# Causal attention and a quantised feed-forward layer on one core: fewer and larger transfers, affine work between the exps, middle batches written out

## The chip, the cores and the metric

The kernel runs on one core of a Trainium2 chip. The metric is the device time of one execution in microseconds (us). Before the change it is 1541.97 us, the median of three runs (1540.56 to 1542.16). The engines are TensorE (PE in the rows, its weight loads PEld), VectorE (DVE), ScalarE (ACT), GpSimd (POOL) and SyncE (SP), which issues transfers.

## The reference, cut to what matters

```
x = x + attn(layernorm(x))          # x: 8 batches x 1024 rows x 256
x = x + ffn(layernorm(x))
attn: q, k, v = x Wq', x Wk', x Wv'; 16 heads of 16; RoPE on q and k (pairs of even and odd columns)
      softmax(mask(q k') / 4) v, causal; then Wo'
ffn:  rows of x and columns of rhs rounded to int8 by their largest absolute value;
      product of the integers, times both scales
```

All is float32. The kernel cuts q and k into three bfloat16 parts each, whose products together stand for the float32 product.

## The kernel before, in words

A batch is 1024 rows; a **group** is four heads, so a batch has four groups. The three bfloat16 parts of q and k of a group lie in a **stack**: 96 partitions (six blocks of 16, `Q_PARTS` and `K_PARTS` say which part is in which block), four heads, 1024 columns. One matmul of 128x128 weights and up to 512 columns then gives scores. Rows 96 and 97 of the stack of q hold the negated row maxima, and of the stack of k ones; rows 98 to 127 are zero.

A group takes twelve **steps** (`COMBOS`: a half of the queries and a block of 128 keys). A batch so has 48 steps, numbered 0 to 47 by `at`. In a step, for each of the four heads, PE makes the scores of the next step (L544) into a ring of three banks, ACT takes the exp of this step's (L708), POOL masks the diagonal block (L1132), and PE adds the values of the step before (L561). Between them PE runs the **max pass** of a group ahead: matmuls (L576 for the mask, L579) into three other banks, from which DVE takes the row maxima (L834). `FILLS_AT` says how many such fills a step has; from step `AHEAD` of a group on they belong to the group after next, and after step `AHEAD - 1` DVE negates the maxima (L841 to L847), PE transposes them (`mx`, L609), ACT copies and issues them into the stack (L743, L748).

All else hangs in the steps by tables. `SIDE` places PE's other products, which share one bank (`side_bank`): transposes of the next batch's normalised rows (`xt`), its projections (`qk`, `v`), and of the last batch's the output projection (`wo`), transposes of the rounded rows (`tq`) and the integer product (`ff`). `VECTOR_SIDE` and `SCALAR_SIDE` place DVE's and ACT's part: on ACT `norm`, `rows` and `quant` are affine passes over rows (L754, L764, L772, L775). POOL does RoPE by `ROPE_AT`. SP's program is a list in `run`, and each entry waits for its semaphore before the next is looked at: `store_parts` writes parts to HBM, `load_stack` gathers a group's stack from there in 16 transfers, `move_out` takes a group's output to `attn` and its sums to HBM in five, `load_sums`, `spread_recips` bring the sums back, and after DVE's reciprocal spread them over partitions in eight transfers.

Before the first batch stands a prologue and after the last an end. Batch 0 (`FIRST`) and batch 7 (`LAST`) are written out; batches 1 to 6 are a loop (`Fori`) on each engine, whose semaphore targets and addresses come from registers.

## Time and profile before

| | us |
|---|---|
| median of three runs | 1541.97 |
| the profiled execution | 1541.68 |
| its span, first to last instruction | 1539.2 |
| PE matmuls busy | 1243.8 |
| DVE busy | 997.8 |
| ACT busy | 894.1 |
| POOL busy | 795.2 |

The mean granted TensorE clock is 0.953 of full speed. The chain of work that ended last is 48% PE, 11% issue, 11% DVE, 9% ACT, 7% SP's issues, 6% transfers and 5% POOL. No engine is busy throughout, and each step couples four of them, so that the waits of PE, and what ended them, say more than busy shares.

### The profile page before, as it was taken

Reading aid. Unit: us, or ns where it says so; the run is one execution under the profiler, and the core shown is the slowest. Engines: PE = TensorE matmul, PEld = TensorE weight load, DVE = VectorE, ACT = ScalarE, POOL = GpSimd, SP = SyncE. Lnnn points to the kernel's source line nnn. Section 1 sums busy time; section 2 is a strip of 40 time slices with the busy share of each in tenths; the row PEclk is TensorE's granted clock in tenths of the full one; section 3 lists DMA queues with packets and bytes.
Section 4 is the critical chain, followed back from the end, with each engine's and each line's share of the span. In section 5 each row is a group of like instructions: output and inputs, shape, how many; then the busy total and the mean of one; then the engine's idle time right before and its main releaser. Section 6 shows DMA issues by size and latency. Waiting matters only on the chain.

```text
span 1539.2 us, 30193 instructions
## 1 busy us (share of the span) xinstructions
PE 1243.8 (81%) x7925; PEld 544.5 (35%) x8064; DVE 997.8 (65%) x1960; ACT 894.1 (58%) x1985; POOL 795.2 (52%) x822
## 2 busy tenths in 40 slices
PE   4369998898888888888887988888888988989754
PEld 2123333343433334343333433333343433434212
DVE  6477665767666766767666676576757686677604
ACT  2107665757556675666656575575755666666743
POOL 3682828374561928447291654718375381921212
PEclk9789999999999999999999999999999999999986
DMA  3356273634527164551735346271554527261121
GB/s 129 86 111 94 66 114 94 120 78 79 115 82 140 46 105 103 100 115 51 123 102 103 90 74 120 79 136 52 93 108 96 110 60 130 74 130 16 38 56 50
DMA packets 108310, 141.28 MB, mean 92 GB/s; under 512 B 18160, under 2 KB 70640, under 8 KB 108144
## 3 DMA queue, kind: packets, MB, share of 16 engines
q1 hardware_dynamic: 105072, 138.73, 43.1%
q8 instruction: 80, 1.31, 0.4%
q10 hardware_dynamic: 3072, 0.53, 0.2%
q14 instruction: 86, 0.70, 0.2%
HBM read 78.38 MB, written 34.60 MB: 73 GB/s over the span
## 4 chain that ended last, share of the span: by engine, by line
PE 48%; issue 11%; DVE 11%; ACT 9%; SPq 7%; DMA 6%; POOL 5%; ACTq 2%; DVEq 0%; POOLq 0%
PE o_bank L561 12%; PE scores L544 11%; PE max_bank L579 9%; PE side_bank L598 6%; DVE maxima L834 4%; ACT probs L708 4%; SPq L388 4%; PE side_bank L613 4%; PE side_bank L603 3%; DMA stack_q<-no_max 3%; PE max_bank L576 3%; ACT xn L772 2%; POOL parts L1107 2%; DVE ff_out L948 1%; DVE res L896 1%
## 5 line engine op out<-in xcount | busy, mean ns | idle before, releaser
L834 DVE TENSOR_REDUCE maxima<-max_bank 128x1 f32<-128x512 f32 (+4 forms) x1248 | 759.7, 644 | 455.7 <-PE max_bank L579 398.0
L708 ACT ACTIVATE probs<-scores 128x512 f32<-128x512 f32 (+3 forms) x1536 | 672.9, 492 | 433.5 <-PE scores L544 356.5
L544 PE MATMUL scores<-stack_q,stack_k 128*128 128x512 bf16 (+3 forms) x1460 | 476.7, 332 | 79.7 <-ACT probs L708 58.3
L1132 POOL TENSOR_SCALAR_AFFINE_SELECT probs<-probs 128x512 f32<-128x512 f32 x256 | 165.8, 648 | 555.2 <-ACT probs L708 554.3
L579 PE MATMUL max_bank<-stack_k,stack_q 128*128 128x512 bf16 (+3 forms) x1473 | 437.7, 334 | 8.1 <-DVE maxima L834 5.0
L561 PE MATMUL o_bank<-probs,v_unit 128*32 128x512 f32 (+3 forms) x3072 | 333.3, 507 | 15.8 <-POOL probs L1132 8.3
L544 PEld LDWEIGHTS scores<-stack_q,stack_k 128*128 128x128 bf16 x1536 | 149.5, 99 | 387.5 <-ACT probs L708 254.6
L576 PE MATMUL max_bank<-mask,ident_b 128*128 128x128 bf16 (+2 forms) x736 | 182.8, 248 | 59.7 <-DMA stack_q<-no_max 29.6
L579 PEld LDWEIGHTS max_bank<-stack_k,stack_q 128*128 128x128 bf16 x1536 | 151.6, 100 | 107.9 <-DVE maxima L834 28.7
L576 PEld LDWEIGHTS max_bank<-mask,ident_b 128*128 128x128 bf16 x736 | 72.9, 99 | 143.2 <-DVE maxima L834 75.8
L561 PEld LDWEIGHTS o_bank<-probs,v_unit 128*32 128x32 f32 x3072 | 61.5, 109 | 132.7 <-issue 76.6
L598 PE MATMUL side_bank<-xnT,wk 128*128 128x512 f32 x128 | 68.9, 626 | 21.8 <-ACT raw_k L733 13.2
L603 PE MATMUL side_bank<-wv,xnT 128*128 128x256 f32 x256 | 68.4, 392 | 21.9 <-DVE ff_out L948 12.9
L613 PE MATMUL side_bank<-wo,attn 128*128 128x256 f32 x256 | 68.8, 396 | 19.9 <-DVE attn L886 16.9
L1107 POOL TENSOR_TENSOR swapped<-swapped,sin_t 128x512 f32<-128x512 f32 x64 | 81.3, 1271 | 0.0
L1107 POOL TENSOR_TENSOR raw_q<-raw_q,cos_t 128x512 f32<-128x512 f32 x32 | 40.6, 1269 | 77.3 <-DMA swapped<-raw_q 77.3
L598 PE MATMUL side_bank<-xnT,wq 128*128 128x512 f32 x128 | 67.6, 616 | 10.2 <-DVE ff_out L948 7.2
L1107 POOL TENSOR_TENSOR parts<-rotated,parts 128x512 bf16<-128x512 f32 x64 | 74.2, 1159 | 0.0
L613 PEld LDWEIGHTS side_bank<-wo,attn 128*128 128x128 f32 x256 | 49.8, 199 | 30.8 <-DVE attn L886 17.1
L603 PEld LDWEIGHTS side_bank<-wv,xnT 128*128 128x128 f32 x256 | 45.3, 190 | 39.8 <-DVE ff_out L948 16.9
L764 ACT ACTIVATE xn<-res,shift,rstd 128x256 f32<-128x256 f32 x64 | 34.9, 592 | 38.6 <-DVE shift L919 27.9
L1113 POOL TENSOR_TENSOR res<-res,ff_out 128x512 f32<-128x512 f32 x32 | 40.6, 1267 | 29.8 <-DVE ff_out L948 29.8
(78 smaller groups left out, 1084.8 us busy)
## 6 DMA issues: line engine op xcount, KB each, us to landing
stack_q<-q_scratch SPq DMA_DIRECT2D x192, 128.0 KB
stack_k<-k_scratch SPq DMA_DIRECT2D x192, 128.0 KB
q_scratch<-parts SPq DMA_DIRECT2D x32, 384.0 KB, 2.6
k_scratch<-parts SPq DMA_DIRECT2D x32, 384.0 KB, 2.5
xt<-x SPq DMA_DIRECT2D x8, 1024.0 KB, 5.8
swapped<-raw_q SPq DMA_DIRECT2D x64, 128.0 KB, 4.9
swapped<-raw_k SPq DMA_DIRECT2D x64, 128.0 KB, 2.2
attn<-o_raw SPq DMA_DIRECT2D x128, 64.0 KB
```

The source lines that it names most:

```text
L388: sp.dma_start(stack[z][g][DK * j:DK * (j + 1), :, :], rows.rearrange("(i d) s -> d i s", d=DK)).then_inc(stack_loaded[g], 16)
L544: nc.tensor.matmul(scores[step % RING][:, 0:w], stack[1][g][:, i, P * kb:P * (kb + 1)], stack[0][g][:, i, q0:q0 + w], start=True, stop=Tru ...
L561: last = nc.tensor.matmul(o_bank[32 * i:32 * (i + 1), q0 - BANK * c:q0 - BANK * c + w], v_unit[g % 2][:, kb, i, :], probs[ci % PROB_TILES] ...
L576: nc.tensor.matmul(bank[:, :, kw - P:kw], ident_b[:, :], mask[:, 0:heads, :], start=True, stop=False, skip_group_check=True)
L579: last = nc.tensor.matmul(bank[:, i, :], stack[0][g][:, h0 + i, P * qb:P * (qb + 1)], stack[1][g][:, h0 + i, k0:k0 + kw], start=not diagon ...
L598: last = nc.tensor.matmul(side_bank[:, :], (wq, wk)[z][:, k, P * h:P * (h + 1)], xnT[:, k, BANK * c:BANK * (c + 1)], start=(k == 0), stop= ...
L603: last = nc.tensor.matmul(half[:, s, :], xnT[:, k, P * (2 * n + s):P * (2 * n + s + 1)], wv[:, k, :], start=(k == 0), stop=(k == KH - 1))
L613: last = nc.tensor.matmul(half[:, s, :], attn[:, k, P * (2 * n + s):P * (2 * n + s + 1)], wo[:, k, :], start=(k == 0), stop=(k == KH - 1))
L708: nc.scalar.activation(probs[ci % PROB_TILES][:, i, 0:w], scores[step % RING][:, 0:w], ACT.Exp, scale=float(DK) ** -0.5).then_inc(exp_done, 1)
L834: nc.vector.tensor_reduce(maxima[:, part, qb, h0:h0 + heads], bank, AX.X, ALU.max)\
L1107: nc.gpsimd.tensor_tensor(*args).then_inc(rope_step, 1)
L1132: nc.gpsimd.affine_select(out=block_, in_=block_, compare_op=ALU.is_ge, fill=zero, base=0, pattern=[[0, GH], [1, P]], channel_multiplier=-1)\
```

## The change

The middle batches are written out on all engines in place of the loop. The weights of q and k get another column order (`even_odd_columns`), so that a RoPE pair lies 64 partitions apart and `swap_pairs` moves halves, and the four heads of a group lie side by side in HBM. A stack is then loaded in six transfers of 48, 32 and 16 partitions (`Q_BLOCKS`, `K_BLOCKS`; a part that stands in several blocks is read by a repeating source). The max pass reads 96 rows and the scores 98, so the zeros (`no_max`, memsets) go. Values and ones alternate in `v_unit`, and `move_out` is two transfers: outputs to `attn`, and sums straight to `sums`, without HBM; the reciprocals are spread by one transfer. `AHEAD` is 7, so the max pass begins and ends a step earlier. ACT's affine passes are single entries with a slot after a given exp, DVE's entries have a slot after a given fill, and some move by a step. SP's list is reordered. `scale` of the first half moves from step 34 to 45.

```diff
--- before.py
+++ after.py
-Q_PARTS = (0, 1, 2, 0, 1, 0)
-K_PARTS = (0, 0, 0, 1, 1, 2)
+TWO_ONES = float(np.array([0x3F803F80], np.uint32).view(np.float32)[0])
+Q_BLOCKS = ((0, 3, 3), (0, 2, 2), (0, 1, 1))
+K_BLOCKS = ((0, 1, 3), (1, 2, 2), (2, 3, 1))
...
-AHEAD = 8
+AHEAD = 7
...
-    7: ("xt", 0), 8: ("mx", 0), 9: ("xt", 1), 10: ("xt", 2), 11: ("xt", 3),
+    7: ("mx", 0), 8: ("xt", 0), 9: ("xt", 1), 10: ("xt", 2), 11: ("xt", 3),
...
-    16: [("add", 0), ("row_stats", 0), ("row_stats", 1)], 17: [("row_aggr", 0)],
+    15: [(LAST_SLOT, "add", 0)],
+    16: [(0, "row_stats", 0), (1, "row_stats", 1), (2, "row_aggr", 0)],
...
-    21: [("rows", 0)], 24: [("quant", 0), ("rows", 1)], 27: [("quant", 1), ("rows", 2)],
-    30: [("quant", 2), ("rows", 3)], 33: [("quant", 3)],
...
+for j_ in range(4):
+    SCALAR_SIDE[21 + 4 * j_] = [(1, "rows", 2 * j_), (2, "rows", 2 * j_ + 1)]
+    SCALAR_SIDE[24 + 4 * j_] = [(0, "scaled", 2 * j_), (1, "scaled", 2 * j_ + 1), (2, "quant", j_)]
...
-ROPE_AT = {(0, 1): [0, 2, 1, 2, 1, 3, 3, 2, 3, 3, 2, 2], (0, 2): [2, 2] + [0] * (NC - 2),
-           (1, 3): [3, 2, 2, 1, 3, 3, 3, 2, 3, 2, 3, 1]}
+ROPE_AT = {(0, 1): [0, 0, 2, 2, 2, 3, 2, 3, 2, 3, 2, 3], (0, 2): [2, 2] + [0] * (NC - 2),
+           (1, 2): [0] * 6 + [2, 2, 2, 1, 2, 1], (1, 3): [2, 2, 2, 1, 2, 2, 2, 1, 2, 1, 1, 0]}
...
-                for z, order in enumerate((Q_PARTS, K_PARTS)):
-                    for j, part in enumerate(order):
-                        rows = scratch[z][n, part, GH * DK * g:GH * DK * (g + 1), :]
-                        sp.dma_start(stack[z][g][DK * j:DK * (j + 1), :, :],
-                                     rows.rearrange("(i d) s -> d i s", d=DK)).then_inc(stack_loaded[g], 16)
-                for i in range(GH):
-                    sp.dma_start(stack[0][g][STACK:STACK + 2, i, :], no_max[:, :]).then_inc(stack_loaded[g], 16)
+                for z, blocks in enumerate((Q_BLOCKS, K_BLOCKS)):
+                    half = scratch[z][n, :, P * (g // 2):P * (g // 2 + 1), :].rearrange("r (d i) s -> d r i s", d=DK)
+                    rows = half[:, :, GH * (g % 2):GH * (g % 2 + 1), :]
+                    row = 0
+                    for first, last, times in blocks:
+                        src = rows[:, first:last, :, :]
+                        if last - first < times:
+                            src = src.broadcast_to([DK, times, GH, S])
+                        sp.dma_start(stack[z][g][row:row + DK * times, :, :], src).then_inc(stack_loaded[g], 16)
+                        row += DK * times
...
-                for i in range(GH):
-                    row = DK * (GH * (g % 2) + i)
-                    sp.dma_start(attn[row:row + DK, g // 2, :],
-                                 o_raw[g % 2][32 * i:32 * i + DK, :]).then_inc(o_moved[g % 2], 16)
-                sp.dma_start(sum_scratch[b, GH * g:GH * (g + 1), :],
-                             o_raw[g % 2][DK:P:32, :]).then_inc(o_moved[g % 2], 16)
-
-            def load_sums(b, h):
-
-                for n in range(2):
-                    sp.wait_ge(o_moved[n], 16 * (GH + 1) * (2 * b + h + 1))
-                src = sum_scratch[b, HH * h:HH * (h + 1), :].rearrange("h (n s) -> (h n) s", s=P)
-                sp.dma_start(sums[:, :], src).then_inc(sums_loaded, 16)
+                row = GH * DK * (g % 2)
+                sp.dma_start(attn[row:row + GH * DK, g // 2, :], o_raw[g % 2][0:P:2, :]).then_inc(o_moved[g % 2], 16)
+                row = GH * SB * (g % 2)
+                sp.dma_start(sums[row:row + GH * SB, :], o_raw[g % 2][1:P:2 * DK, :]).then_inc(o_moved[g % 2], 16)
 
...
-                for i in range(HH):
-                    src = rec_scratch[b, HH * h + i:HH * h + i + 1, :].broadcast_to([DK, S])
-                    sp.dma_start(recips[DK * i:DK * (i + 1), :], src).then_inc(recips_loaded, 16)
+                src = rec_scratch[b, HH * h:HH * (h + 1), :].unsqueeze(1).broadcast_to([HH, DK, S])
+                sp.dma_start(recips[:, :], src).then_inc(recips_loaded, 16)
...
-                    store_parts(b, 1, 1, 1)
+                    load_stack(b, 2)
+                    load_stack(b, 3)
                     move_out(b - 1, 3)
-                    load_sums(b - 1, 1)
-                    load_stack(b, 2)
+                    load_residual(b - 1)
                     spread_recips(b - 1, 1)
-                    load_residual(b - 1)
-                    load_stack(b, 3)
                 if body.ahead:
...
-            with sp.Fori(1, B - 1) as b:
+            for b in range(1, B - 1):
                 run(middle(b))
...
-                nc.tensor.matmul(scores[step % RING][:, 0:w], stack[1][g][:, i, P * kb:P * (kb + 1)],
-                                 stack[0][g][:, i, q0:q0 + w], start=True, stop=True).then_inc(scores_ready, 1)
+                nc.tensor.matmul(scores[step % RING][:, 0:w], stack[1][g][0:STACK + 2, i, P * kb:P * (kb + 1)],
+                                 stack[0][g][0:STACK + 2, i, q0:q0 + w], start=True, stop=True)\
+                    .then_inc(scores_ready, 1)
...
-                    last = nc.tensor.matmul(bank[:, i, :], stack[0][g][:, h0 + i, P * qb:P * (qb + 1)],
-                                            stack[1][g][:, h0 + i, k0:k0 + kw],
+                    last = nc.tensor.matmul(bank[:, i, :], stack[0][g][0:STACK, h0 + i, P * qb:P * (qb + 1)],
+                                            stack[1][g][0:STACK, h0 + i, k0:k0 + kw],
...
-                        exps(b, g, ci, range(0, 2))
-                        if ci == 2 and g > 0:
-                            copy_o(b, g - 1, 1)
-                        elif ci == 2 and body.tail:
-                            copy_o(b - 1, GROUPS - 1, 1)
-                        if ci == 6:
-                            copy_o(b, g, 0)
-                        exps(b, g, ci, range(2, GH))
+                        for i in range(GH):
+                            exps(b, g, ci, [i])
+                            if i == 1 and ci == 2 and g > 0:
+                                copy_o(b, g - 1, 1)
+                            elif i == 1 and ci == 2 and body.tail:
+                                copy_o(b - 1, GROUPS - 1, 1)
+                            if i == 1 and ci == 6:
+                                copy_o(b, g, 0)
+                            for slot, kind, n in SCALAR_SIDE.get((g, ci), []):
+                                if slot == i:
...
-                dve.wait_ge(sums_loaded, 16 * (2 * b + h + 1))
+                for n in range(2):
+                    dve.wait_ge(o_moved[n], 32 * (2 * b + h + 1))
                 nc.vector.reciprocal(sums[:, :], sums[:, :]).then_inc(sums_inverted, 1)
 
             def scale_attn(b, h):
-                dve.wait_ge(recips_loaded, 16 * HH * (2 * b + h + 1))
-                for n in range(2):
-                    dve.wait_ge(o_moved[n], 16 * (GH + 1) * (2 * b + h + 1))
+                dve.wait_ge(recips_loaded, 16 * (2 * b + h + 1))
                 nc.vector.tensor_tensor(attn[:, h, :], attn[:, h, :], recips[:, :], ALU.mult).then_inc(attn_scaled, 1)
...
-                nc.gpsimd.tensor_copy(v_unit[g % 2][:, :, :, 0:DK], src).then_inc(v_unit_ready, 1)
+                nc.gpsimd.tensor_copy(v_unit[g % 2][:, :, :, 0:2 * DK:2], src).then_inc(v_unit_ready, 1)
...
-    rows = np.arange(P) % DK
-    sign = np.where(rows % 2 == 0, np.float32(-1), np.float32(1))[:, None]
-    cos = np.cos(angle).astype(np.float32)[rows // 2]
-    sin = np.sin(angle).astype(np.float32)[rows // 2] * sign
+    rows = np.arange(P) // HH
+    sign = np.where(rows < half, np.float32(-1), np.float32(1))[:, None]
+    cos = np.cos(angle).astype(np.float32)[rows % half]
+    sin = np.sin(angle).astype(np.float32)[rows % half] * sign
     return np.ascontiguousarray(cos), np.ascontiguousarray(sin.astype(np.float32))
+
+
+def even_odd_columns(w):
+
+    t = np.asarray(w).T.reshape(D, HEADS // HH, HH, DK // 2, 2)
+    return np.ascontiguousarray(t.transpose(0, 1, 4, 3, 2).reshape(D, D))
 
 
```

ACT, where a middle batch ends and the next begins (L708 is the exp; in the changed kernel it is L706). Before, the end of the loop's body and the first instructions behind the loop:

```order
L704 REGISTER_ALU
L708 ACTIVATE probs<-scores 128x128
L704 REGISTER_ALU
L708 ACTIVATE probs<-scores 128x128
L813 REGISTER_ALU
L813 COMPARE_AND_BRANCH
L708 ACTIVATE probs<-scores 128x512 x4
L708 ACTIVATE probs<-scores 128x384 x4
```

The changed kernel at the start of the last batch:

```order
L706 ACTIVATE probs<-scores 128x128 x4
L706 ACTIVATE probs<-scores 128x512 x10
L716 ACTIVATE o_raw<-o_bank 128x512
L706 ACTIVATE probs<-scores 128x512 x2
L706 ACTIVATE probs<-scores 128x384 x2
```

The branch, and the register work before each exp, are gone.

SP at the start of the last batch (the middle batches have the same order, with the load of the next x ahead of it). Before:

```order
L374 DMA k_scratch<-parts 128x3x512
L402 DMA attn<-o_raw 16x1024 x4
L404 DMA sum_scratch<-o_raw 4x1024
L412 DMA sums<-sum_scratch 64x128
L388 DMA stack_q<-q_scratch 16x4x1024 x6
L388 DMA stack_k<-k_scratch 16x4x1024 x6
L391 DMA stack_q<-no_max 2x1024 x4
L418 DMA rec_scratch<-sums 64x128
L426 DMA recips<-rec_scratch 16x1024 x8
L432 DMA res<-x 128x8x256
```

Now:

```order
L380 DMA k_scratch<-parts 128x3x512
L399 DMA stack_q<-q_scratch 48x1x4096
L399 DMA stack_q<-q_scratch 32x1x4096
L399 DMA stack_q<-q_scratch 16x4096
L399 DMA stack_k<-k_scratch 48x1x4096
L399 DMA stack_k<-k_scratch 32x1x4096
L399 DMA stack_k<-k_scratch 16x4096
```

The stack of group 2 now stands ahead of the last group's output, for which SP waits, and in six transfers in place of sixteen; that of group 3 follows right behind it.

ACT in the first steps of group 2 of the last batch, from `rows` (xn<-res) to `quant`. Before:

```order
L708 ACTIVATE probs<-scores 128x512 x4
L772 ACTIVATE xn<-xn,magic,row_inv 128x256 x2
L775 ACTIVATE quant_0<-xn,magic 128x512
L764 ACTIVATE xn<-res,shift,rstd 128x256 x2
L708 ACTIVATE probs<-scores 128x384 x4
L708 ACTIVATE probs<-scores 128x256 x2
```

Now:

```order
L706 ACTIVATE probs<-scores 128x512
L769 ACTIVATE xn<-xn,magic,row_inv 128x256
L706 ACTIVATE probs<-scores 128x512
L769 ACTIVATE xn<-xn,magic,row_inv 128x256
L706 ACTIVATE probs<-scores 128x512
L774 ACTIVATE quant_0<-xn,magic 128x512
L706 ACTIVATE probs<-scores 128x512
L706 ACTIVATE probs<-scores 128x384 x2
L762 ACTIVATE xn<-res,shift,rstd 128x256
L706 ACTIVATE probs<-scores 128x384
L762 ACTIVATE xn<-res,shift,rstd 128x256
L706 ACTIVATE probs<-scores 128x384
```

Five affine passes in a row have become single ones between exps, and the last two stand a step later.

## Rows read from the trace of the kernel before

**Rows 1.** The page's first part: busy us, share of the span, instructions.

```profile
PE 1243.8 (81%) x7925; PEld 544.5 (35%) x8064; DVE 997.8 (65%) x1960; ACT 894.1 (58%) x1985; POOL 795.2 (52%) x822
```

**Rows 2.** Stretches of batch 2: length, busy us by engine, clock, DMA share, GB/s.

```profile
446.00:451.00 5.00, 2.21 (x12) 0.81 (x6) 0.76 (x2) 1.67 (x4) 1.48 (x2) 0.58 0.25 87
466.00:471.00 5.00, 4.95 (x35) 1.79 (x29) 4.74 (x10) 4.24 (x11) 0.68 (x2) 1.00 1.06 137
471.00:476.00 5.00, 2.60 (x23) 1.19 (x22) 1.91 (x6) 2.97 (x8) 0.00 (x0) 1.00 0.54 69
486.00:491.00 5.00, 5.00 (x26) 2.16 (x26) 3.35 (x6) 3.60 (x8) 0.79 (x2) 1.00 1.06 152
```

**Rows 3.** ACT's timeline, last step and three first, batches 5-6, 6-7, 0-1.

```profile
1162.69 1.08 ACT L708 ACTIVATE probs<-scores 128x128 f32<-128x128 f32 x4 [0.25 <-PE scores L544]
1167.48 2.07 ACT L708 ACTIVATE probs<-scores 128x512 f32<-128x512 f32 x4 [3.72 <-issue]
...
1176.89 0.38 ACT L708 ACTIVATE probs<-scores 128x256 f32<-128x256 f32 x1 [1.28 <-PE scores L544]
...
1341.71 1.07 ACT L708 ACTIVATE probs<-scores 128x128 f32<-128x128 f32 x4 [0.25 <-PE scores L544]
...
1348.70 0.71 ACT L708 ACTIVATE probs<-scores 128x256 f32<-128x256 f32 x2 [0.55 <-PE scores L544]
...
262.55 1.15 ACT L708 ACTIVATE probs<-scores 128x128 f32<-128x128 f32 x4 [0.17 <-PE scores L544]
...
273.35 0.71 ACT L708 ACTIVATE probs<-scores 128x256 f32<-128x256 f32 x2 [0.47 <-PE scores L544]
```

**Rows 4.** PE's timeline at the second jump of the loop.

```profile
626.17 0.39 PE L544 MATMUL scores<-stack_q,stack_k 128*128 128x512 bf16 x1 [2.50 <-ACT probs L708]
```

**Rows 5.** Waits of the whole run: us in total, times, longest us.

```profile
PE scores L544 <- ACT probs L708: 58.3, 63, 3.3
...
PE max_bank L576 <- DMA stack_q<-no_max: 29.6, 8, 13.1
```

**Rows 6.** The chain of waits in the prologue: start us, us, what.

```profile
75.16 7.24 DMA stack_q<-no_max
```

**Rows 7.** Timeline of batch 4, step 30: ACT's affine work, PE behind it.

```profile
1102.42 1.09 ACT L764 ACTIVATE xn<-res,shift,rstd 128x256 f32<-128x256 f32 x2
...
1103.93 0.34 PE L544 MATMUL scores<-stack_q,stack_k 128*128 128x384 bf16 x1 [1.57 <-ACT probs L708]
```

**Rows 8.** Groups by line and shape: busy us, mean ns; idle before, by releaser.

```profile
L603 PE MATMUL side_bank<-wv,xnT 128*128 128x256 f32 x256 | 68.4, 392 | 21.9 <-DVE ff_out L948 12.9 <-DVE quantT L940 6.2 <-ACT v_all L739 2.1
...
L618 PE MATMUL side_bank<-ident_b,quant 128*128 128x128 bf16 x128 | 17.9, 231 | 25.2 <-DVE ff_out L948 9.5 <-ACT quant L775 8.9 <-DVE res L896 6.7
```

**Rows 9.** Timeline of the end: the last group's sums and reciprocals.

```profile
1485.45 2.43 SPq L402 DMA_DIRECT2D attn<-o_raw  x4
...
1489.86 0.51 SPq L412 DMA_DIRECT2D sums<-sum_scratch  x1
1492.00 0.94 DVE L880 RECIPROCAL sums<-sums 64x128 f32<-64x128 f32 x1 [18.99 <-DMA sums<-sum_scratch]
...
1494.89 3.58 SPq L426 DMA_DIRECT2D recips<-rec_scratch  x8
...
1500.30 1.23 DVE L886 TENSOR_TENSOR attn<-attn,recips 128x1024 f32<-128x1024 f32 x1 [7.36 <-DMA recips<-rec_scratch]
```

**Rows 10.** DMA issues of the run: KB each, median us to landing.

```profile
res<-x SPq DMA_DIRECT2D x8, 1024.0 KB, 6.7
result<-res SPq DMA_DIRECT2D x32, 256.0 KB, 2.7
```

**Rows 11.** DVE's timeline in the prologue: thirteen early fills.

```profile
106.62 6.80 DVE L834 TENSOR_REDUCE maxima<-max_bank 128x2 f32<-128x256 f32 x13
```

**Rows 12.** Groups by shape: weight loads of both widths, POOL's value layout.

```profile
L579 PEld LDWEIGHTS max_bank<-stack_k,stack_q 128*128 128x128 bf16 x1536 | 151.6, 100 | 107.9 <-DVE maxima L834 28.7 <-issue 23.5
...
L613 PEld LDWEIGHTS side_bank<-wo,attn 128*128 128x128 f32 x256 | 49.8, 199 | 30.8 <-DVE attn L886 17.1 <-issue 3.7
...
L1124 POOL COPY v_unit<-v_all 128x512 f32<-128x512 f32 x32 | 19.5, 609 | 0.0
```

More of the change, by code:

```diff
@@ L137 @@
+    34: [(0, "amax", 3), (1, "row_scale", 3), (3, "finish", 1)],
+    35: [(LAST_SLOT, "quantT", 2)], 37: [(LAST_SLOT, "finish", 2)],
+    39: [(LAST_SLOT, "quantT", 3)], 41: [(LAST_SLOT, "finish", 3)], 45: [(0, "scale", 0)],
 }
@@ L687, in _ @@
             run(FIRST)
-            with pe.Fori(1, B - 1) as b:
+            for b in range(1, B - 1):
                 run(middle(b))
@@ L767, in quantise, with normalise_rows @@
[L767 to L774 removed]
+            def normalise_rows(n, k):
+                j, s = divmod(k, 2)
+                if s == 0:
+                    act.wait_ge(shift2_ready, 4 * n + j + 1)
+                    if positive(5 * (4 * n + j)):
+                        act.wait_ge(rows_step, 5 * (4 * n + j))
+                nc.scalar.activation(xn2[:, s, :], res[:, k, :], ACT.Identity, bias=shift2[:, k:k + 1],
+                                     scale=rstd2[:, k:k + 1]).then_inc(rows_step, 1)
@@ L776, in quantise, with affine @@
                     .then_inc(rows_step, 1)
+            def affine(body, kind, n):
+                if kind == "norm" and body.ahead:
+                    normalise(body.b + 1, n)
+                elif kind == "rows" and body.tail:
+                    normalise_rows(body.b - 1, n)
+                elif kind == "scaled" and body.tail:
+                    scale_to_int8(body.b - 1, n)
+                elif kind == "quant" and body.tail:
+                    quantise(body.b - 1, n)
             place_group = [0]
@@ L798, in run @@
                                     empty(kind, n, body.use(gs, kind, n), b + 1, GROUPS * b + gs + 1)
-                        for kind, n in SCALAR_SIDE.get((g, ci), []):
-                            if kind == "norm" and body.ahead:
-                                normalise(b + 1, n)
-                            elif kind == "rows" and body.tail:
-                                normalise_rows(b - 1, n)
-                            elif kind == "quant" and body.tail:
-                                quantise(b - 1, n)
             for s in range(SB):
@@ L812, in _ @@
             run(FIRST)
-            with act.Fori(1, B - 1) as b:
+            for b in range(1, B - 1):
                 run(middle(b))
@@ L817, in _ @@
             for kind, n in END_SCALAR:
-                if kind == "rows":
-                    normalise_rows(B - 1, n)
-                else:
+                for s in range(2):
+                    if kind == "rows":
+                        normalise_rows(B - 1, 2 * n + s)
+                    else:
+                        scale_to_int8(B - 1, 2 * n + s)
+                if kind == "quant":
                     quantise(B - 1, n)
@@ L992, in run @@
                             take_max(bf, gf, f)
-                            for kind, n in extra[k:k + 1]:
+                            for slot, kind, n in extra:
+                                if slot == k:
+                                    side(body, g, kind, n)
+                        for slot, kind, n in extra:
+                            if slot >= len(fills):
                                 side(body, g, kind, n)
-                        for kind, n in extra[len(fills):]:
-                            side(body, g, kind, n)
                         if ci == AHEAD - 1 and fills:
@@ L1040, in _ @@
             run(FIRST)
-            with dve.Fori(1, B - 1) as b:
+            for b in range(1, B - 1):
                 run(middle(b))
@@ L1185, in _ @@
             run(FIRST)
-            with pool.Fori(1, B - 1) as b:
+            for b in range(1, B - 1):
                 run(middle(b))
```

105 lines of the change are left out of this document (47 added, 58 removed), and 6 rows, old and new, of the table SIDE.

## The prediction

> **What bounds the kernel now.** I read the busy shares first, then the stretches of one batch, then ACT's timeline where batches meet, then the waits of PE. The reader is to see that no engine is full: PE's matmuls are busy for 81% of the span, the other three for 52% to 65% [rows 1]. A stretch in the middle of a batch is PE's alone (5.00 of 5 us), but where the batch begins PE is busy for 2.21 of 5 at a mean clock of 0.58, so partly at 1.2 instead of 2.4 GHz, and where a stack is loaded for 2.60 of 5 at the full clock [rows 2]. So the time is PE's work plus the stretches in which PE waits, and each part of the change is priced by the wait that it can take away. There are three such waits: the jump of the loop, the stack, and small ones in most steps, for ACT's exps and for the one side bank.
>
> **Writing out the middle batches.** Rows 3 give one passage three times, from the first exp of a batch's last step to the first exp of the next batch's third step. With the jump (batch 5 to 6) it takes 1176.89 - 1162.69 = 14.2 us, and ACT stands 3.72 us at the jump with nothing that the trace shows to wait for. From 6 to 7, where no jump is, 1348.70 - 1341.71 = 7.0 us. Each engine jumps for itself and the stalls come one behind the other: PE waits 2.50 us for ACT's first exp after a jump [rows 4] before it reaches its own. There are five jumps back: 5 x 7.2 = 36.0 us. The entry into the loop, 0 to 1, takes 273.35 - 262.55 = 10.8 us, 3.8 more than the plain passage. Together 39.8. I take 38, since a batch that starts later meets its stack load, which doesn't depend on PE, a little less late. The register work before each exp costs nothing that I count: four exps of 512 columns take 2.07 us behind a jump, in the loop [rows 3], which is the rate of exps that follow each other without a wait. What would take the gain back is a stall of straight code on its fetch; the passage from 6 to 7 runs into straight code and shows none.
>
> **Stacks.** PE waited 29.6 us for the last transfers of a stack, eight times, 13.1 of them in the prologue, where nothing else was there to do [rows 5]; so 16.5 us over seven batches. Before, SP reached this load behind the output of the last group, and issued 16 transfers. Now it stands first, with six. The need comes one step earlier too (AHEAD 7, some 3 us), but the issue comes by far more: at the start of the batch instead of behind ACT's copy in its third step and two trips through HBM. The transfer itself I don't know in its new shape. While a stack was loaded the queue was full (share 1.06) at 137 GB/s, and a like stretch with other transfers in it had 152 [rows 2]. At 137 a stack's twelve blocks of 128 KB, 1.57 MB, take 11.5 us, with 1 MB of x ahead of them (6.7 us for such a load [rows 10]): 18 us. The need is seven steps into the batch, at 2.3 to 3 us a step (the plain passage has three in 7.0) 16 to 20 us; so even unimproved it is about met. I take all 16.5; the ends are 0 and 16.5.
>
> **ACT's affine passes.** In step 30 of batch 4 five passes stood in a row, the last pair 1.09 us, and PE waited 1.57 us for the exp behind them [rows 7]. Over the run PE waited 58.3 us for exps [rows 5], of which the five jumps have 5 x 2.50 = 12.5; 45.8 are left, that is the upper end. The passes do not become fewer, they only stand singly, and steps 24, 28, 32 and 36 each still get three. A single pass of half a microsecond is covered by the two exps that the ring of three score banks holds, a row of five is not. But a step whose exps and passes are longer than PE's work stays ACT's. I take 14, about a third. The lower end is below nothing: one wait of 1.57 us more per batch, where `mx` and three passes now meet in step 32, 8 x 1.6 = 13 us lost.
>
> **DVE's entries and the side bank.** PE waited for DVE to free the bank: 12.9 + 6.2 before the `v` products, 9.5 + 6.7 before the `tq` transposes [rows 8], 35.3 us. Half of the entries that free it now stand in the step of the product itself instead of the next. This adds a wait on DVE: its entry waits for PE's product, four matmuls of 0.392 us [rows 8], and queued behind it are the next step's row maxima, for which PE waits once three banks are full. I take 10 us; the ends are a loss of 12, as the same wait turned round, and 35.
>
> **The end.** From SP's first issue to DVE's scaling 1485.45 to 1500.30 = 14.9 us [rows 9]. Gone are three of five issues (3 x 2.43 / 4 = 1.8), the trip of the sums back from HBM (1489.86 to 1492.00, 2.1) and seven of eight issues (7 x 0.45 = 3.1); against that one transfer of 512 KB lands later than the last of eight small ones. The small one took 1500.30 - 1494.89 - 3.58 = 1.8 behind its issue; for 512 KB the nearest rows are 2.7 us for 256 KB and 6.7 for 1 MB [rows 10], so 4.3, 2.5 more. 7.0 - 2.5 = 4.5 (6.1 to 2.1 by the two ends). Inside batches the same chain has ten steps of slack. The Trainium skill, page "DMA: Bandwidth & Descriptors", section "Why a DMA increments its semaphore by 16 and not by 1", says that a transfer spreads over at most as many of the 16 engines as divide the outermost dimension of both sides, and the new source has 8 outermost. By that rule it would take as long as 1 MB on all, 6.7 us, and this term would be 2.1 instead of 4.5; no row before shows such a transfer.
>
> **The prologue.** The stack's last transfer landed 7.24 us behind its issue [rows 6], ten issues go, and with the rate above the first stack is there some 4 us sooner. But three more fills now stand ahead of the first `mx`, at 6.80 / 13 = 0.52 us each [rows 11]: 1.6. Net 2.5 (4 to -1.6). The memsets that go ended before the first stack was asked for.
>
> **At nothing:** the strided copy of values on POOL (0.609 us, 32 times [rows 12]) may double: 20 us on an engine that is idle for half the span, hidden unless a diagonal mask queues behind it. RoPE on POOL ends a step sooner by its table. The other column order is made outside the device time. Weights of 96 or 98 rows instead of 128: no row has them; the nearest are 100 ns for bfloat16 and 199 for float32, both of 128 columns [rows 12]. I take 100.
>
> **Sum.** 38 + 16.5 + 14 + 10 + 4.5 + 2.5 = 85.5 off the profiled execution's 1541.7 (span 1539.2, 2.5 around it; the median of the runs is 0.3 above): 1456.
>
> **Rivals.** (a) The small waits and the stack give nothing, because another wait stands right behind each: the chain of engines in a step is as tight as before, or the stack is again late at its earlier need. For it speaks that DVE and ACT are 58% and 65% busy and tied to each step, against it that most of PE's waits name just the two that are moved. Nothing but the loop and the two ends: 1541.7 - 38 - 7 = 1497; with a part of the stack 1490. 17 in 100. (b) They go nearly whole, 55 of the 81 us of the exps and the side bank: 1541.7 - 38 - 16.5 - 55 - 7 = 1425. It needs every step to be PE's; 12 in 100. (c) Straight code stalls on its fetch as much as the loop did: 1541.7 - 47.5 = 1494; the passage into batch 7 speaks against it, 3 in 100. (d) Slower than before: weight loads of 96 and 98 rows take the rate of the float32 ones, 99 ns more each. There are 1536 for the max pass and as many for the scores; a third of them (by the steps' widths) stand ahead of matmuls of 256 columns or fewer, which don't hide them: 1024 x 0.096 = 98 us, 1456 + 98 = 1554. It decides from 84 ns per such load on. Nothing in the rows ties the load's time to its rows, and nothing excludes it: 4 in 100. The Trainium skill, page "TensorE: Matmul & The Clock Gate", section "LDWEIGHTS (loading the stationary operand)", says that columns alone set a load's time, whatever the contraction; by that (d) costs nothing and its time is the forecast's. All loads in rows 12 have 128 rows, so this trace can't say.
>
> **The numbers.** My forecast has 64 in 100. The range of 8 in 10 reaches from (b), 1425, to 1495, where (a) ends. Of one sign: faster 0.95, from the forecast, (a), (b) and (c); within 0.2%, which is about what a measurement of this kernel can tell from no change, 0.01; slower 0.04, from (d).
>
> **What would show it.** No wait of ACT for nothing at a batch's start, and a passage there of about 7 us. No wait of PE for a stack after the prologue. PE's wait for exps near 30 us in place of 58. The end some 4 us shorter from the last copy to the scaling. Middle batches some 11 us shorter each (a sixth of the loop's 36 us, and a seventh or eighth of the stack's, the exps' and the bank's terms), at a full clock throughout. It is wrong if PE's weight loads are longer than 100 ns, or if PE's waits for row maxima grow by what the others lose.

## The result and the profile after

The changed kernel takes 1494.2 us, the median of four runs (1491.2 to 1498.3), against 1541.3 for the kernel before in the same runs: a ratio of 0.970 (95% interval 0.967 to 0.974). It is faster, but at the very end of the range, and as a ratio just past it: the upper end, 1495 us, was 0.9695 of the time before. The gain is 47 us where 85.5 were forecast. The profiled execution has 1491.35 us, and a span of 1489.6.

The page's first part after the change, in the columns of [rows 1]:

```profile
PE 1265.1 (85%) x8032; PEld 544.5 (37%) x8064; DVE 977.9 (66%) x1951; ACT 889.0 (60%) x1985; POOL 798.3 (54%) x822
```

The loop's stall is gone. ACT's timeline of the passage from batch 5 to 6, as in [rows 3], has it in 1124.19 - 1117.01 = 7.2 us, where it had 14.2:

```profile
1117.01 1.30 ACT L706 ACTIVATE probs<-scores 128x128 f32<-128x128 f32 x4 [0.24 <-PE scores L541]
...
1124.19 0.71 ACT L706 ACTIVATE probs<-scores 128x256 f32<-128x256 f32 x2 [0.32 <-PE scores L541]
```

But each batch but the first now has a step 7 of 11.3 to 15.3 us, from its first exp to that of step 8; it took 2.8 before. The timelines of SP, DVE, PE and ACT around step 7 of batch 3 (start us, us, engine, what, and in brackets the idle time before it and what ended it):

```profile
604.79 0.49 SPq L359 DMA_DIRECT2D xt<-x  x1
607.36 1.87 SPq L399 DMA_DIRECT2D stack_q<-q_scratch  x3
609.27 1.80 SPq L399 DMA_DIRECT2D stack_k<-k_scratch  x3
611.33 1.80 SPq L399 DMA_DIRECT2D stack_q<-q_scratch  x3
613.17 1.80 SPq L399 DMA_DIRECT2D stack_k<-k_scratch  x3
615.10 0.52 SPq L410 DMA_DIRECT2D attn<-o_raw  x1
615.66 0.59 SPq L412 DMA_DIRECT2D sums<-o_raw  x1
...
630.46 0.94 DVE L888 RECIPROCAL sums<-sums 64x128 f32<-64x128 f32 x1 [7.91 <-DMA sums<-o_raw]
631.33 1.81 DVE L841 TENSOR_REDUCE maxima<-max_bank 128x1 f32<-128x512 f32 x3
...
632.01 0.29 PE L574 MATMUL max_bank<-mask,ident_b 128*128 128x128 bf16 x1 [7.69 <-DVE maxima L841]
...
633.25 0.60 ACT L752 ACTIVATE xt<-xt,shift,rstd 128x256 f32<-128x256 f32 x1 [8.40 <-DVE shift L882]
```

Read it from the top. SP issues 1 MB of x and two stacks, 3.1 MB, and only then the outputs and the sums of the last group. The sums, 16 KB, are issued at 615.66 and land 14.7 us later. DVE comes to the reciprocal, an entry of step 5, and waits there for 7.91 us; the row maxima of the following fills stand behind it, PE has no free bank for the max pass, and ACT waits for a `shift` that is queued on DVE too. One late 16 KB stops three engines. The stretches of the same batch (length, busy us of PE, PEld, DVE, ACT, POOL, clock, DMA share, GB/s) show the full transfers and what the stop leaves behind, a granted clock of 0.50, PE's lower level of 1.2 GHz, after it had stood:

```profile
606.00:612.00 6.00, 5.94 (x44) 2.30 (x43) 5.17 (x10) 5.11 (x12) 1.27 (x2) 1.00 1.06 278
612.00:618.00 6.00, 6.00 (x46) 2.04 (x45) 5.71 (x14) 4.40 (x12) 1.87 (x3) 1.00 1.04 188
...
627.00:630.00 3.00, 0.00 (x0) 0.00 (x0) 0.00 (x0) 0.00 (x0) 0.00 (x0) 0.50 1.01 193
630.00:633.00 3.00, 0.99 (x5) 0.50 (x6) 2.54 (x4) 0.00 (x0) 0.00 (x0) 0.50 0.73 226
```

Over the run, the waits (us in total, times, longest us); the last two rows answer to [rows 5]:

```profile
DVE sums L888 <- DMA sums<-o_raw: 71.9, 9, 15.4
...
PE max_bank L574 <- DVE maxima L841: 66.3, 27, 10.3
ACT xt L752 <- DVE shift L882: 57.8, 7, 10.1
...
PE scores L541 <- ACT probs L706: 31.0, 57, 1.6
...
PE max_bank L574 <- DMA stack_k<-k_scratch: 13.0, 3, 10.1
```

The seven stops (six for ACT, which has no next batch in the last) show three times, once on each engine; beside them the first row has 15.4 us and the third 10.1 of other waits, in the end and the prologue. PE's waits for exps have halved from 58.3, and no stack is waited for behind the prologue to speak of (10.1 of the 13.0 are one wait there). The groups that answer to [rows 8] and [rows 12]:

```profile
L577 PEld LDWEIGHTS max_bank<-stack_k,stack_q 96*128 96x128 bf16 x1536 | 151.4, 100 | 157.7 <-DVE maxima L841 79.3 <-issue 19.3
L541 PEld LDWEIGHTS scores<-stack_q,stack_k 98*128 98x128 bf16 x1536 | 148.6, 98 | 338.3 <-ACT probs L706 228.0 <-issue 84.9 <-DMA stack_q<-max_rows 3.2
...
L601 PE MATMUL side_bank<-wv,xnT 128*128 128x256 f32 x256 | 66.2, 383 | 2.7 <-ACT v_all L737 2.1 <-ACT raw_k L731 0.7
...
L616 PE MATMUL side_bank<-ident_b,quant 128*128 128x128 bf16 x128 | 17.8, 229 | 12.7 <-ACT quant L774 8.9 <-DVE ff_out L954 2.9
```

Weight loads of 96 and 98 rows take what those of 128 took, so rival (d) is out; the Trainium skill's rule that the prediction set beside it (page "TensorE: Matmul & The Clock Gate", section "LDWEIGHTS (loading the stationary operand)"), that columns alone count, agrees with the trace. DVE's part of the waits for the bank fell from 35.3 us to 2.9. The end, in the timeline that answers to [rows 9]:

```profile
1435.34 0.50 SPq L410 DMA_DIRECT2D attn<-o_raw  x1
...
1442.22 0.61 SPq L425 DMA_DIRECT2D recips<-rec_scratch  x1
1442.88 0.46 SPq L431 DMA_DIRECT2D res<-x  x1
1450.56 1.23 DVE L892 TENSOR_TENSOR attn<-attn,recips 128x1024 f32<-128x1024 f32 x1 [10.23 <-DMA recips<-rec_scratch]
```

1450.56 - 1435.34 = 15.2 us, against 14.9: nothing gained.

### The profile page after: what moved, and what is told of

It reads as the page before. It is cut to its first block, busy times and chain, and to the rows that moved or that the text cites. A ratio compares the mean times of both kernels' runs of the same rounds, so it can differ in the third digit from the quotient of the medians.

```text
span 1489.6 us, 23300 instructions
## 1 busy us (share of the span) xinstructions
PE 1265.1 (85%) x8032; PEld 544.5 (37%) x8064; DVE 977.9 (66%) x1951; ACT 889.0 (60%) x1985; POOL 798.3 (54%) x822
## 4 chain that ended last, share of the span: by engine, by line
PE 45%; DVE 15%; ACT 13%; DMA 12%; POOL 7%; SPq 4%; issue 3%; ACTq 1%; POOLq 0%; DVEq 0%
PE o_bank L559 11%; PE scores L541 10%; DVE maxima L841 8%; PE max_bank L577 8%; DMA sums<-o_raw 7%; ACT probs L706 7%; PE side_bank L596 5%; PE side_bank L611 4%; SPq L399 4%; POOL parts L1110 3%; PE side_bank L601 3%; DMA k_scratch<-parts 2%; DMA stack_k<-k_scratch 2%; PE max_bank L574 2%; ACT xn L769 2%
## 5 line engine op out<-in xcount | busy, mean ns | idle before, releaser
L706 ACT ACTIVATE probs<-scores 128x512 f32<-128x512 f32 (+3 forms) x1536 | 694.4, 495 | 366.0 <-PE scores L541 345.3
L541 PE MATMUL scores<-stack_q,stack_k 98*128 98x512 bf16 (+3 forms) x1536 | 502.2, 334 | 36.2 <-ACT probs L706 31.0
L577 PE MATMUL max_bank<-stack_k,stack_q 96*128 96x512 bf16 (+3 forms) x1536 | 464.0, 339 | 19.9 <-DVE maxima L841 16.2
L541 PEld LDWEIGHTS scores<-stack_q,stack_k 98*128 98x128 bf16 x1536 | 148.6, 98 | 338.3 <-ACT probs L706 228.0
L574 PE MATMUL max_bank<-mask,ident_b 128*128 128x128 bf16 (+1 forms) x704 | 171.0, 243 | 80.5 <-DVE maxima L841 66.3
L577 PEld LDWEIGHTS max_bank<-stack_k,stack_q 96*128 96x128 bf16 x1536 | 151.4, 100 | 157.7 <-DVE maxima L841 79.3
L611 PE MATMUL side_bank<-wo,attn 128*128 128x256 f32 x256 | 73.0, 414 | 19.6 <-DVE attn L892 17.2
L596 PE MATMUL side_bank<-xnT,wk 128*128 128x512 f32 x128 | 68.1, 619 | 14.2 <-ACT raw_k L731 12.8
L752 ACT ACTIVATE xt<-xt,shift,rstd 128x256 f32<-128x256 f32 x64 | 38.2, 607 | 58.0 <-DVE shift L882 57.8
L888 DVE RECIPROCAL sums<-sums 64x128 f32<-64x128 f32 x16 | 15.1, 941 | 71.9 <-DMA sums<-o_raw 71.9
L762 ACT ACTIVATE xn<-res,shift,rstd 128x256 f32<-128x256 f32 x64 | 38.7, 610 | 28.7 <-DVE shift L925 28.5
```

The source lines that it names most:

```text
L541: nc.tensor.matmul(scores[step % RING][:, 0:w], stack[1][g][0:STACK + 2, i, P * kb:P * (kb + 1)], stack[0][g][0:STACK + 2, i, q0:q0 + w], ...
L574: nc.tensor.matmul(bank[:, :, kw - P:kw], ident_b[:, :], mask[:, 0:heads, :], start=True, stop=False, skip_group_check=True)
L577: last = nc.tensor.matmul(bank[:, i, :], stack[0][g][0:STACK, h0 + i, P * qb:P * (qb + 1)], stack[1][g][0:STACK, h0 + i, k0:k0 + kw], star ...
L596: last = nc.tensor.matmul(side_bank[:, :], (wq, wk)[z][:, k, P * h:P * (h + 1)], xnT[:, k, BANK * c:BANK * (c + 1)], start=(k == 0), stop= ...
L611: last = nc.tensor.matmul(half[:, s, :], attn[:, k, P * (2 * n + s):P * (2 * n + s + 1)], wo[:, k, :], start=(k == 0), stop=(k == KH - 1))
L706: nc.scalar.activation(probs[ci % PROB_TILES][:, i, 0:w], scores[step % RING][:, 0:w], ACT.Exp, scale=float(DK) ** -0.5).then_inc(exp_done, 1)
```

## The experiments

**The stop of step 7.** My theory: transfers issued ahead of the sums make them late, and DVE's place in its program makes that the stop of all engines. The rival: a batch's start has too many transfers, and any order only moves the wait. First, the fourth stack behind the sums.

```
-                    load_stack(b, 3)
                     move_out(b - 1, 3)
                     load_residual(b - 1)
                     spread_recips(b - 1, 1)
+                    load_stack(b, 3)
```

> Only SP's order at a batch's start is changed: the fourth stack (1.5 MB) is asked for behind the moving of the last group's outputs and sums and the spreading of their reciprocals, instead of ahead of them. Queue theory (the sums stand in SP's queue behind 3.1 MB of stacks, DVE waits for them at its place in step 5, and everything queued behind it on DVE stops): seven batches lose the 9 to 10 us of their step 7, so 1494 - 65 = about 1430, the sums land within 6 us of their issue and step 7 takes about 3 us in all batches. Rival, bandwidth (the transfers of a batch's start are simply too many): the wait only changes its name, to the stack or the reciprocals, and the time stays within 10 us of 1494. Rival, another wait of equal length stands behind DVE's (the scores banks, x): 1470 to 1494 with the empty stretch still there.

Measured: 1442.6 us (0.937 of before, 0.934 to 0.939). Step 7 took 3.1 to 4.4 us. The stack that was moved makes another small transfer late: in the chain of waits of batch 3 (start, us, what), ACT's 8 KB of row maxima, issued right behind it, take 9.5 us. PE waits for them once in each of these seven batches, 0.6 to 2.6 us:

```profile
617.44 9.52 DMA stack_q<-max_rows
```

So the order counts for most of the stop, 52 us; the rival holds for a rest. Second, the sums by a DMA of ACT's, behind its copy:

```
-                sp.dma_start(sums[row:row + GH * SB, :], o_raw[g % 2][1:P:2 * DK, :]).then_inc(o_moved[g % 2], 16)
+            def move_sums(b, g):
+                act.wait_ge(o_copied, 2 * (GROUPS * b + g + 1))
...
+                act.dma_start(sums[row:row + GH * SB, :], o_raw[g % 2][1:P:2 * DK, :]).then_inc(o_moved[g % 2], 16)
```

> The sums are moved by a DMA that ACT issues right behind its copy, not SP; SP's order, with both stacks ahead of the outputs, stays. Queue theory in its strict form (a transfer waits for those issued before it by the same engine alone): the sums land 2 to 6 us behind their issue though the stacks are under way, step 7 takes about 3 us, 1425 to 1440. If instead the DMA engines themselves are what is full, whoever issues: the sums still land some 15 us late and the time stays at 1480 to 1494. ACT's issue costs 32 times at most half a microsecond, 5 to 10 us if none of it is hidden.

Measured: 1499.5 us. The run doesn't decide, since DVE's reciprocal waited for the outputs too, which SP still moved late:

```profile
DVE sums L896 <- DMA attn<-o_raw: 71.2, 9, 15.5
```

So it was run again, with a semaphore for the sums alone; DVE waits for the outputs only ahead of the scaling.

```
-                    dve.wait_ge(o_moved[n], 32 * (2 * b + h + 1))
+                    dve.wait_ge(sums_moved[n], 16 * (2 * b + h + 1))
...
```

> On the changed kernel (1494), the sums alone are moved by a DMA of ACT's with a semaphore of their own; DVE's reciprocal waits for them only, its scaling also for the outputs, which SP still moves behind both stacks. In the run before it, DVE's wait took in the outputs, so the sums' own landing could not be read. If a transfer waits only for those of its own issuer: the sums land 2 to 6 us behind the issue, step 7 takes about 3 us, 1425 to 1440. If the 16 DMA engines are what is full, whoever asks: landing 10 us or more, 1480 to 1494.

Measured: 1451.3 us (0.943, 0.938 to 0.948), step 7 still 3.3 to 8.0 us. The chain of waits, batch 3, which here begins at 597.0:

```profile
602.82 13.82 DMA sums<-o_raw
```

The sums are asked for 5.8 us into the batch (9.5 in the changed kernel), and these 3.7 us are most of the 4.8 by which step 7 of this batch is shorter. Their landing takes 13.8 us against 14.7: a queue of their own doesn't pass them by the stacks. The Trainium skill, page "DMA: Bandwidth & Descriptors", section "Issuing engines are not separate DMA queues", says that transfers of all issuers run on the same 16 engines and interleave; the trace agrees. Third, nothing on SP, only DVE's place:

```
-    4: [...], 5: [(0, "sums", 1)], 6: [(0, "shift", 0)], 11: [(0, "scale", 1)],
+    4: [...], 6: [(0, "shift", 0)], 9: [(0, "sums", 1)], 13: [(0, "scale", 1)],
```

> SP's order stays; on DVE alone the reciprocal of the last half's sums moves from step 5 to step 9, and the scaling behind it from step 11 to step 13. If DVE's waiting at its place in the program is what stops the batch, step 7 shrinks from 12 to 15 us to about 3 and the time is 1425 to 1445, though the sums land as late as before. If the full queue itself is what holds the batch, the stop moves to the scaling or to the last batch's output rows and the time is 1480 to 1494.

Measured: 1424.1 us (0.925, 0.923 to 0.927), step 7 is 2.9 us in every batch. Its stretches around step 7 of batch 3, which begins at 589.0:

```profile
596.00:602.00 6.00, 5.53 (x40) 1.94 (x38) 5.71 (x15) 4.69 (x12) 1.40 (x3) 1.00 1.01 186
602.00:608.00 6.00, 5.25 (x36) 1.85 (x36) 5.48 (x19) 4.22 (x9) 2.29 (x2) 1.00 1.04 199
608.00:614.00 6.00, 5.63 (x45) 2.50 (x42) 5.08 (x12) 4.85 (x11) 0.64 (x1) 1.00 0.99 240
```

The transfers are as full as before and PE works on. Two entries of a table are worth 70 us: the stop was DVE waiting at its place, and the late sums were only its occasion.

**The loop.** The kernel before, with `for b in range(1, B - 1):` in place of `Fori` on all five engines.

> The kernel before with nothing but its middle batches written out on all five engines. The loop's term was 38 us: 1541 - 38 = 1503, with no idle time of ACT at a batch's start. If stacks that are late anyway take part of it back, 1510 to 1525; if straight code stalls as the jump did, 1541.

Measured: 1503.6 us (0.977, 0.974 to 0.980). 37.4 us less (30 to 40 by the interval), as forecast.

**The side bank.** On the version with the late reciprocal, DVE's emptying entries go back to the step behind the product's; two of twelve:

```
-    15: [(LAST_SLOT, "add", 0)],
-    16: [(0, "row_stats", 0), (1, "row_stats", 1), (2, "row_aggr", 0)],
+    16: [(0, "add", 0), (0, "row_stats", 0), (1, "row_stats", 1), (2, "row_aggr", 0)],
...
-    41: [(LAST_SLOT, "finish", 3)],
+    42: [(0, "finish", 3)],
```

> On the version with the late reciprocal (1424), only DVE's entries that empty the side bank (add, quantT, finish) go back to the step behind the product's, at its start; ACT's table and the rest of DVE's stay. By the prediction's term for the bank: 10 us, 1434. If the products wait for the bank as they did (35 us before): up to 1459. If the wait on DVE in the product's own step cost as much as it saved: 1424 or some us less.

Measured: 1488.2 us (0.968, 0.963 to 0.973), 64 us more, over the upper end of 35. The waits of this run show why:

```profile
PE side_bank L598 <- DVE ff_out L951: 13.1, 12, 1.2
...
PE max_bank L571 <- DVE quantT L943: 11.1, 6, 2.2
...
PE side_bank L613 <- DVE ff_out L951: 10.5, 7, 1.7
...
PE max_bank L571 <- DVE res L899: 8.9, 7, 1.4
PE side_bank L613 <- DVE res L899: 6.4, 7, 0.9
...
PE side_bank L598 <- DVE quantT L943: 5.1, 12, 0.6
...
PE side_bank L593 <- DVE ff_out L951: 3.8, 6, 0.6
PE side_bank L593 <- DVE res L899: 3.5, 6, 0.6
```

They add up to 62 us, where the run without the edit has 2.9. Besides the `v` and `tq` products of [rows 8] the `qk` products wait (L593), and the max pass waits for row maxima that stand behind an emptying entry (L571), 20 us. The other way round, this edit alone on the kernel before, with its batches written out:

> The kernel before with its batches written out (1503.6) and one more edit: DVE's entries that empty the side bank (add, quantT, finish) stand in the step of the product itself. The prediction gave this 10 us: 1494. The reverse edit cost 64 us on the new version, and the waits of PE for these entries in the run without the loop add up to about 50 us: 1440 to 1455.

Measured: 1465.5 us (0.952, 0.948 to 0.956), 38 us less than 1503.6. That is less than in the other direction; a wait for POOL's masks has grown from 6.6 us to 27.7, which may be why (no run tests it):

```profile
PE o_bank L576 <- POOL probs L1149: 27.7, 16, 3.7
```

**ACT's passes.** On the version with the late reciprocal, same steps, but two or three in a row behind the step's four exps; the line of `quant`:

```
-    SCALAR_SIDE[24 + 4 * j_] = [(0, "scaled", 2 * j_), (1, "scaled", 2 * j_ + 1), (2, "quant", j_)]
+    SCALAR_SIDE[24 + 4 * j_] = [(3, "scaled", 2 * j_), (3, "scaled", 2 * j_ + 1), (3, "quant", j_)]
...
```

> On the version with the late reciprocal (1424), ACT's affine passes keep their steps but stand all behind the step's four exps again (two or three in a row) instead of one behind an exp each. The prediction's reason was that a pass that stands singly is covered by the exps that the ring of three banks holds: then this gives back most of what the passes gave, 14 us or more, 1438 to 1450. Rival, the step numbers: what counted is that no step has five passes any more; then 1424 to 1430.

Measured: 1408.8 us (0.916, 0.913 to 0.919), faster by 15. Neither theory's time came: placing the passes singly costs time. ACT's timeline of step 24 in batch 4, first with single passes, then grouped:

```profile
828.52 0.60 ACT L706 ACTIVATE probs<-scores 128x512 f32<-128x512 f32 x1 [1.66 <-PE scores L541]
831.76 0.60 ACT L769 ACTIVATE xn<-xn,magic,row_inv 128x256 f32<-128x256 f32 x1 [2.64 <-DVE row_inv L941]
832.27 0.57 ACT L706 ACTIVATE probs<-scores 128x512 f32<-128x512 f32 x1
```

```profile
824.09 1.09 ACT L706 ACTIVATE probs<-scores 128x512 f32<-128x512 f32 x2 [0.33 <-PE scores L541]
825.06 1.09 ACT L769 ACTIVATE xn<-xn,magic,row_inv 128x256 f32<-128x256 f32 x2
826.18 0.72 ACT L774 ACTIVATE quant<-xn,magic 128x512 bf16<-128x512 f32 x1
```

The first pass, moved behind the step's first exp, comes 2.64 us before DVE has its `row_inv`, and three exps wait behind it. Behind the fourth exp it waits for nothing; over the run ACT's waits for `row_inv` fall from 24.6 us to 7.7. It is the stop of step 7 again, on another engine. Then the steps of the passes as before, every third, with five in a row at 24, 27 and 30:

```
-    SCALAR_SIDE[21 + 4 * j_] = [(3, "rows", 2 * j_), (3, "rows", 2 * j_ + 1)]
-    SCALAR_SIDE[24 + 4 * j_] = [(3, "scaled", 2 * j_), (3, "scaled", 2 * j_ + 1), (3, "quant", j_)]
+    SCALAR_SIDE.setdefault(21 + 3 * j_, []).extend([(3, "rows", 2 * j_), (3, "rows", 2 * j_ + 1)])
+    SCALAR_SIDE[24 + 3 * j_] = [(3, "scaled", 2 * j_), (3, "scaled", 2 * j_ + 1), (3, "quant", j_)]
...
```

> The version with grouped passes (1409), but ACT's passes for the last batch's rows stand as before at every third step (21 to 33; steps 24, 27 and 30 get five passes in a row), with the two DVE entries they need. If the five in a row are what cost: by the step of this place in before without the loop (7.9 us against 3.9 now) and its neighbours, some 4 us per batch, 1409 + 28 = 1437; at the prediction's size, 14: 1423. If only the side bank counted: 1409.

Measured: 1439.6 us (0.935, 0.930 to 0.939), 31 more; step 30 takes 7.2 us instead of 3.9. But not all of it is the price of five in a row. In step 27 of batches 1 to 7 the passes wait for an input again, here in batch 4:

```profile
853.74 1.09 ACT L770 ACTIVATE xn<-xn,magic,row_inv 128x256 f32<-128x256 f32 x2 [1.60 <-DVE row_inv L942]
```

The kernel before has no such wait there, and its step 27 takes 4.0 us where this run's takes 5.6: the passes went back to their old steps, and DVE's entries that feed those in step 27 did not. That is 7 x 1.6 = 11 us of the 31. So the change's new steps give some 20 us, by this estimate, and its single places take 15 back. All tables of before at once, on the version with the late reciprocal:

> On the version with the late reciprocal (1424), the tables of ACT's and DVE's side work (and one step of POOL's) are those of the kernel before, the passes behind the step's exps, the last reciprocal still in step 9 and its scaling in 13. By the prediction's sizes (14 for the passes, 10 for the side bank): 1448. By the steps of this version's trace beside those of before without the loop (middle batches 161.5 against 173.5 us, of which the stack's step is 3.7): up to 7 x 8 = 57 us, 1480. If the tables give nothing: 1424.

Measured: 1556.1 us (1.013, 1.009 to 1.017). The scaling of a batch's first half, back in step 34, waits for its reciprocals, and step 35 takes 11.2 us. It is the same kind of stop, since DVE waits for transfers there. Without it, some 8 us in seven batches, 1498 are left, near the 1424 - 15 + 31 + 64 = 1504 of the runs above, or 1493 with 20 in place of 31; the run tells no more.

**The stacks.** The version with grouped passes, the stacks in twelve transfers of 16 rows:

```
-                        sp.dma_start(stack[z][g][row:row + DK * times, :, :], src).then_inc(stack_loaded[g], 16)
+                        sp.dma_start(stack[z][g][DK * j:DK * (j + 1), :, :], rows[:, part, :, :])\
+                            .then_inc(stack_loaded[g], 16)
...
```

> The version with grouped passes (1409), its stacks loaded by twelve transfers of 16 rows, as before the change, instead of six of 16 to 48, at the same place in SP's order. If the new shape is what made the stack early enough (137 against 170 to 280 GB/s): the loads take some 5 us longer, the start of a batch waits in its steps 7 to 9, 7 x 3 to 5 us, 1430 to 1445. If the place in SP's order alone did it: 1409 to 1414.

Measured: 1436.8 us (0.933, 0.929 to 0.937), 28 more, but not where it was expected: steps 7 to 9 are 0.4 us longer together. The waits are for the prologue's stack, for single stacks, and for row maxima that lie behind a stack:

```profile
PE max_bank L570 <- DMA stack_k<-k_scratch: 20.5, 8, 12.6
...
PE scores L537 <- DMA stack_q<-max_rows: 12.1, 6, 2.9
```

With six transfers they were 13.1 and 2.9. The two rows grow by 17 us; the mean granted clock is 0.947 instead of 0.961, and no single wait holds the rest.

**The end.** Grouped passes; the last reciprocals in eight transfers of one head:

> The version with grouped passes (1409) with one edit at the very end: the last half's reciprocals are spread by eight transfers of one head, as before the change, instead of one of eight heads. In the changed kernel the one transfer landed 8.3 us behind its issue; before, from the first of eight issues to DVE's scaling it took 5.4. If the shape of the single transfer is what takes so long: 3 us less, 1406, and about 5.4 us from issue to scaling. If the last eight wait for something else: 1409.

Measured: 1406.6 us (0.915, 0.911 to 0.919), the fastest version, though the 2 us to the one with one transfer are within the scatter of its runs (1404 to 1410). The timeline has 1366.71 - 1361.27 = 5.4 us from the first issue to the scaling. Since this also puts the residual's load further from the first transfer, that load was moved ahead, with one transfer and with eight:

> The version with grouped passes (1409); at the very end, for the last batch alone, SP loads the residual (1 MB) before it spreads the reciprocals instead of right behind their one transfer. In the changed kernel that transfer took 8.3 us from issue to scaling with the residual issued 0.66 us behind it. If the residual's 1 MB is what slows it: 5 to 6 us now, 1406. If its own shape (8 rows outermost) does: 8.3 us again, 1409.

> As the run beside it, with the last reciprocals in eight transfers of one head: 1406, some 5.4 us from the first issue to the scaling, if the shape alone mattered; another 1 to 2 us less if the residual also got in the way of the eight.

Measured: 1409.9 (one run) and 1407.3 us, within the scatter, so the timelines alone can decide. The single transfer, with the residual landed and nothing behind it, in the first one's timeline:

```profile
1360.83 0.61 SPq L425 DMA_DIRECT2D recips<-rec_scratch  x1
1367.26 1.23 DVE L892 TENSOR_TENSOR attn<-attn,recips 128x1024 f32<-128x1024 f32 x1 [8.45 <-DMA recips<-rec_scratch]
```

6.4 us; the eight took 5.4 again. Of the 8.3 us, 1.9 were the residual and 6.4 the transfer's own. While it ran alone, from 1362 to 1365, the 16 DMA engines were busy for 0.49 of the time, as if eight of them worked.

## Why the prediction was right in part, and where it was wrong

- **The loop** (38): 37.4 by its own run.
- **Stacks** (16.5): the waits went, and the twelve transfers cost 28, so the shape and number alone are worth more than all I took. The step that failed stands here: "Now it stands first, with six." I priced what the stacks gain by being first and not who is then behind them. Of moving out I looked at the length of the chain ("Inside batches the same chain has ten steps of slack"), which is the slack up to the scaling; the reciprocal, its second link, has its place in step 5, with DVE's row maxima behind it. This is 70 us, by the run that moves the reciprocal. For DVE's entries and the side bank I had asked what is queued behind a new wait; here I did not, though the order of SP and DVE's table show it, and [rows 10] has 6.7 us for 1 MB alone.
- **The rivals.** (The shares that speak for (a) there stand the wrong way round: DVE is 65% busy, ACT 58%.) The time fits (a), 1497 and 1490, but not its reason: the waits for stacks, exps and bank did go. That the time came out near (a) is luck: larger gains, less a loss of 70 us that (a) doesn't have. Without the stop the time meets (b), 1424 against 1425, but the number only: by the runs that take out one part each, the loop is worth 37, the bank 64, the stacks 28 and the passes some 5, together 134 for the 117 that went, so the parts overlap, and they are not those of (b). PE's waits for row maxima, named as a sign of error, grew from 26.1 to 66.3 us. (c) is out: no stall at a passage.
- **The bank** (10): mis-sized; 38 on the old kernel, 64 on the new. The upper end left out the `qk` products, 14.1 us of such waits in the kernel before, and the row maxima behind an entry, and the wait of DVE that I set against the gain cost nothing that shows.
- **ACT's passes** (14): 31 - 15 = 16 looks right, but 11 of the 31 are the wait of the mixed tables: some 5 by this estimate. The reason was wrong: "singly" cost 15, and the new steps gained. Whether they gain by having three passes in place of five or by standing further behind their inputs is open. (The rows for this term, [rows 7], are of batch 5; step 30 takes 7.8 us in all middle batches.)
- **The end** (4.5): nothing. The transfer of 512 KB took 8.3 us instead of 4.3. By the rule of the Trainium skill that the prediction weighed there (page "DMA: Bandwidth & Descriptors", section "Why a DMA increments its semaphore by 16 and not by 1") it was 6.7; the runs agree with it, 6.4 once the residual is out of the way.
- **The prologue** (2.5): the first exp at 114.2 instead of 115.8, 1.5. Two more runs with the old prologue have it at 115.0 and 114.2, the others with the new one at 113.9 to 114.9 (116.3 with the stacks in twelve transfers), so a gain of 1.5 is not clear of the scatter.
- **The sum.** From before to the version with the late reciprocal 117 us went, where 85.5 were forecast; 70 came back in step 7. Middle batches, forecast 11 us shorter, went from 176.4 to 180.9 to 170.5 to 172.4, and to some 161 without the stop.

## What to carry to other kernels

When a large transfer moves forward in a queue, list the small ones that it passes, and for each the place in the consumer's program at which it is waited for; the wait costs what stands behind that place, not what the transfer weighs. An engine that runs in order should meet an entry only once its input is there: two entries placed later were worth 70 us here, the loop 37. Spacing side work out over steps pays only as far as each piece still finds its input ready.

## What the runs showed of the hardware

A transfer of 8 KB, ACT's row maxima, took 1.9 us in the median of the changed kernel and 9.5 behind a stack. One of 16 KB, the sums, took 3.4 us at the end, where only 256 KB were under way with it, and 8.7 to 15.4 us at a batch's start with some megabytes under way, issued by SP or by ACT. With six transfers of 16 to 48 rows the stacks and x moved at 278 GB/s in the first 6 us and at 188 in the next 6. PE came back at a clock of 0.50 after it had stood for 7.7 us.
